# A four-layer attention network on eight cores: loads, norms, feed-forwards and stage ends reordered, biases as fp32r rows, batches of six

**Profile.** One profiled execution on the slowest core, in us unless ns is written; L12 is line 12 of the kernel. 1 busy time (PEld: TensorE's weight loads), 2 busy tenths in 40 slices (PEclk: granted clock), 3 DMA queues, 4 the chain that ended last, 5 costly groups with the idle time before them and its releaser, 6 DMA issues.

```text
span 351.5 us, 7439 instructions; the slowest of 8 cores (341.4 to 351.5 us)
## 1 busy us (share of the span) xinstructions
PE 330.8 (94%) x3036; PEld 253.3 (72%) x3036; DVE 189.6 (54%) x405; ACT 165.5 (47%) x406; POOL 52.0 (15%) x55
## 2 busy tenths in 40 slices
PE   8998999898789999999998998999897999999986
PEld 6565666877767888777866786666677978676665
DVE  0698663352397777766233279763321314977341
ACT  1255668151377766674260243777312011367742
POOL 9280040000200000000098020000124001100000
PEclk9899999999999999999999999999995559999998
DMA  7059910000800000000068700000028600000000
GB/s 203 7 123 342 320 32 2 2 2 0 345 0 1 2 1 0 2 2 1 2 224 160 157 2 0 5 2 3 3 31 128 162 0 0 2 2 2 3 2 6
DMA packets 4411, 20.03 MB, mean 57 GB/s; under 512 B 1856, under 2 KB 2004, under 8 KB 3866
## 3 DMA queue, kind: packets, MB, share of 16 engines
q1 hardware_dynamic: 3248, 18.32, 17.5%
q0 software_dynamic: 832, 1.14, 2.5%
q10 hardware_dynamic: 298, 0.10, 0.2%
HBM read 12.28 MB, written 0.05 MB: 35 GB/s over the span
## 4 chain that ended last, share of the span: by engine, by line
PE 84%; DVE 10%; ACT 3%; issue 2%; DVEq 0%; ACTq 0%
PE PS L499 9%; PE PS L509 9%; PE PS L478 7%; PE PS L1034 7%; PE PS L247 7%; PE PS L1016 5%; PE PS L1001 5%; PE PS L256 5%; PE PS L491 3%; PE PS L268 2%; DVE mx L626 2%; PE PS L319 2%; PE PS L309 2%; DVE mx L1105 2%; PE PS L399 2%
## 5 line engine op out<-in xcount | busy, mean ns | idle before, releaser
L626 DVE TENSOR_REDUCE mx<-PS 128x1 f32<-128x482 f32 (+3 forms) x117 | 71.1, 651 | 17.5 <-PE PS L478 16.8
L595 ACT ACTIVATE PT<-PS 128x400 f32<-128x400 f32 x144 | 62.2, 505 | 17.1 <-PE PS L499 16.0
L478 PE MATMUL PS<-Kcat,Qbd 128*128 128x482 f32 (+1 forms) x108 | 46.5, 449 | 1.4 <-issue 0.7
L499 PE MATMUL PS<-Qbd,Kcat 128*128 128x400 f32 x144 | 46.6, 373 | 0.8 <-ACT Qbd L589 0.8
L247 PE MATMUL PS<-const 128*128 128x112 f32 x244 | 42.6, 309 | 0.6 <-ACT sK L851 0.6
L247 PEld LDWEIGHTS PS<-const 128*128 128x128 f32 x244 | 37.6, 219 | 3.7 <-issue 2.5
L509 PE MATMUL PS<-PT,Vaug 128*32 128x100 f32 (+1 forms) x1152 | 34.7, 253 | 0.0
L509 PEld LDWEIGHTS PS<-PT,Vaug 128*32 128x32 f32 (+1 forms) x1152 | 24.0, 109 | 13.1 <-issue 8.1
L1105 DVE TENSOR_REDUCE mx<-PS 128x1 f32<-128x482 f32 (+3 forms) x39 | 25.1, 656 | 10.8 <-PE PS L1016 10.6
L499 PEld LDWEIGHTS PS<-Qbd,Kcat 128*128 128x128 f32 x144 | 24.9, 182 | 7.4 <-ACT PT L595 4.0
L1066 ACT ACTIVATE P<-PS,shift 128x482 f32<-128x482 f32 (+1 forms) x36 | 23.7, 659 | 11.6 <-DVE shift L1112 11.5
(11 more groups left out here) (213 smaller groups left out, 508.2 us busy)
## 6 DMA issues: line engine op xcount, KB each, us to landing
Kcat<-kh SPq DMA_DIRECT2D x22, 180.5 KB, 4.3
W<-in_w SPq DMA_DIRECT2D x1, 2944.0 KB, 9.6
wc<-in_w1c SPq DMA_DIRECT2D x1, 2688.0 KB, 17.0
ws<-in_w1s SPq DMA_DIRECT2D x1, 2048.0 KB, 8.5
Kcat<-kl SPq DMA_DIRECT2D x11, 180.5 KB, 4.7
W<-in_w SPq DMA_DIRECT2D x1, 1920.0 KB, 7.4
Kleft<-kh POOLq DMA_DIRECT2D x16, 45.1 KB, 4.7
W<-in_w SPq DMA_DIRECT2D x2, 320.0 KB, 6.6
```

The source lines that it names most:

```text
L478: last = pe.matmul(out, Qbd[:, t // 3, q0:q0 + 128], Kcat[:, t // 3, part], start=True, stop=True)
L499: pe.matmul(PS[0:TC[c], 4 + k % 3, 0:GQ], Kcat[:, g, TO[c]:TO[c] + TC[c]], Qbd[:, g, :], start=True, stop=True).then_inc(sem("st"), 1)
L595: act.activation(PT8[0:TC[c], k % RING, :], PS[0:TC[c], 4 + k % 3, 0:GQ], ACT.Exp, scale=S8)\
L626: dve.tensor_reduce(mx8[0:rows8(t), t, k:k + 1], PS[0:rows8(t), i % 3, 0:MC[k]], AX.X, ALU.max)\
```

**Timings so far.**

| what | value |
| --- | --- |
| measured, median of 3 | 351.93 us (351.45 to 357.04) |
| profiled execution | 353.35 us, span of the slowest core (core 6) 351.5 us |
| spans of the eight cores | 341.4 to 351.5 us |
| granted clock, mean of a core | 0.951 (core 6) to 0.995 (core 7, 346.1 us) |
| busy on core 6 | PE 330.8 us (94%), DVE 189.6 (54%), ACT 165.5 (47%), POOL 52.0 (15%) |
| chain of waits, by engine | PE 84%, DVE 10%, ACT 3%, issue 2% |
| exponentials of the three cross8 stages (ACT L595) | 144, mean 505 ns |
| values of the three cross8 stages (PE L509) | 1152 records, 34.7 us |
| warm matmuls (PE L247) | 244 records, 42.6 us |

**Reference program.**

```python
x = L0(x, ctx)          # x (8, 100, 128), ctx (8, 1444, 96)
x = L1(x, ctx); x = L2(x, ctx); x = L3(x, ctx)
# L0: 16 heads of 8:   x + softmax(q k^T / sqrt(8)) v Wo + bo, k and v from ctx (1444 keys)
# L1: x + self-attention(layernorm(x)), 16 heads of 64, 100 keys
#     x + cross-attention(layernorm(x), ctx), 16 heads of 64, 1444 keys
#     x + (lin * gelu(gate)) @ w_ff2 + b_ff2, lin and gate of 512 from layernorm(x)
# L2: self-attention, cross-attention to ctx (16 heads of 8), MLP 128-512-512-128 (relu),
#     each as x = layernorm(x + ...)
# L3: x + causal self-attention, x + cross-attention to ctx (16 heads of 8), x + MLP 128-512-128 (gelu),
#     each on layernorm(x)
```

**Change tried.**

- Biases: the bias rows are copied to an fp32r tile of 128 rows, its value in rows 0 to 4 and its rounding remainder in rows 32 to 36, zeros elsewhere (GpSimd does it once). `bias4`, `self8_bias` and `cross_q_bias` use it; stage 0's query bias stays fp32.
- Turned maxima: `nm_pe` turns an fp32r tile of 98 columns, all zero but the last two, against an fp32r identity.
- Batches of six: six chunks of turned scores, then six of values, instead of three and three; the ring of exponentials has 12 places, before 6.
- Start: the weights come in smaller loads, the third replicated key group follows the first query projection, GpSimd forms the remainders of stage 0's keys from an fp32 copy in SBUF that ScalarE makes, and the warm-up is 9 matmuls of 228 columns, before 11 of 100.
- Self-attention with heads of 64: values, reciprocals, normalization, turning and output projection go in halves or quarters, each with its own wait.
- Cross-attention with heads of 64: the query projection is handed on in halves and its products in six pieces; some of the weighted-value work runs earlier.
- Norms and feed-forwards: key projections and biases change places; more warm matmuls in stages 1 and 2.

```diff
+        rowr = sb("rowr", [128, ROWB["end"]], F32R)
...
-        nm8, nm2 = sb("nm8", [128, QT]), sb("nm2", [128, QT, 2], F32R)
-        nmleft = sb("nmleft", [4 * LEFT, 4, 2])
+        nm8, nm2 = sb("nm8", [128, QT]), sb("nm2", [128, 2], F32R)
+        nmrow = sb("nmrow", [128, 3, 98], F32R)
+        nmleft = sb("nmleft", [4 * LEFT, 4, 98], F32R)
...
-        identR = sb("identR", [S, S], F32R)
+        identR = sb("identR", [128, 128], F32R)
...
-        RING = 6
...
+        RING = 12
...
+        def split_bias(name):
+            return rowr[:, ROWB[name]:ROWB[name] + 128]
+
+        def split_ind(cols):
+            return rowr[:, ROWB["ind"] + cols.start:ROWB["ind"] + cols.stop]
...
-        WARM_START = 11
+        WARM_START = 9
...
         def bias4(pe, name):
 
+            pe.wait_ge(*at("bias_split", 0, 3))
             pe.wait_ge(*tile_free(name))
-            pe.matmul(tile(name, GQ), rowbias(name, 4), ind(4, GQ), start=True, stop=False, skip_group_check=True)
+            pe.matmul(tile(name, GQ), split_bias(name), split_ind(slice(0, GQ)), start=True, stop=False, skip_group_check=True)
...
+            for j in range(4) if n == 0 else ():
+                part = slice(TH * j, TH * (j + 1))
+                pool.wait_ge(*at("kf_done", 0, j + 1))
+                pool.tensor_tensor(kl[:, part], kf[:, part], kh[:, part].bitcast(F32), ALU.subtract).then_inc(sem("kl_done"), 1)
...
-        START = {1: ("k", 0), 2: ("k", 1), 3: ("k", 2), 4: ("k", 3), 5: ("r", 3), 6: ("r", 4), 7: ("r", 5),
-                 8: ("k", 4), 9: ("k", 5), 10: ("k", 6)}
+        START = [("k", 0), ("k", 1), ("k", 2), ("r", 3), ("k", 3), ("r", 4), ("r", 5), None, ("v", 0), ("v", 1), ("v", 2)]
+        START_STEPS = [step for step in START if step]
...
+        def start_pe(pe, step):
+            kind, j = step
+            bank, earlier = start_bank(step), START_STEPS.index(step) - 4
+            if earlier >= 0:
+                pe.wait_ge(*start_gone(START_STEPS[earlier]))
+            if kind == "k":
+                pe.wait_ge(sem("w0k_in"), 16)
+                pe.matmul(PS[:, bank, 0:TH], wcol(0, "k", rows=C + 1), ctxT[:, TH * j:TH * (j + 1)], start=True, stop=True)\
+                  .then_inc(sem("kproj"), 1)
+            elif kind == "r":
+                rep_pe(pe, j)
+            else:
+                pe.wait_ge(sem("w0_in"), 16)
+                values_pe(pe, 0, j, bank)
...
+            if kind == "k":
+                part = slice(TH * j, TH * (j + 1))
+                act.wait_ge(*at("kproj", 0, j + 1))
+                act.activation(kh[:, part], PS[:, bank, 0:TH], ACT.Copy).then_inc(sem("kh_done"), 1)
+                act.activation(kf[:, part], PS[:, bank, 0:TH], ACT.Copy).then_inc(sem("kf_done"), 1)
...
-        BATCH = 3
+        BATCH = 6
...
         def cross_q_bias(pe, n):
             pe.wait_ge(*at("qr_split", n, 0))
             for bank, part in QUERIES:
-                pe.matmul(PS[:, bank, part], rowbias(f"qr{n}", 5), ind(5, GQ + LEFT)[:, part], start=True, stop=False,
+                pe.matmul(PS[:, bank, part], split_bias(f"qr{n}"), split_ind(part), start=True, stop=False,
                           skip_group_check=True)
...
+            if n == 0:
+                pe.matmul(PS[:, 4, 0:S], rowbias("qr0", 5), ind(5, S), start=True, stop=False, skip_group_check=True)
             pe.matmul(PS[:, 4, 0:S], wcol(n, "qr", 0), src[:, :], start=False, stop=True, skip_group_check=True)\
               .then_inc(sem("qr_full"), 1)
+            if n == 0:
+                rep_pe(pe, 2)
+                pe.matmul(PS[:, 3, S:GQ + LEFT], rowbias("qr0", 5), ind(5, GQ + LEFT)[:, S:GQ + LEFT], start=True, stop=False,
+                          skip_group_check=True)
...
-            pe.wait_ge(sem("const_in"), 16)
+            pe.wait_ge(sem("turners"), 2)
             pe.wait_ge(*at("nm_low", n, g + 2))
             pe.wait_ge(*at("nm_left", n, 1))
             pe.wait_ge(*at("nm_split", n, g))
             pe.wait_ge(*at("qr_split", n, 2))
             for j in range(3):
-                pe.matmul(PS[96:98, 3, 128 * j:128 * j + 128], nm2[:, 3 * g + j, :].bitcast(F32), ident, start=True, stop=True)
-            pe.matmul(PS[96:98, 3, GQ - LEFT:GQ], nmleft[:, g, :], left16, start=True, stop=True).then_inc(sem("nmT"), 1)
+                pe.matmul(PS[0:98, 3, 128 * j:128 * j + 128], nmrow[:, j, :], identR[:, :], start=True, stop=True)
+            pe.matmul(PS[0:98, 3, GQ - LEFT:GQ], nmleft[:, g, :], left16R[:, :], start=True, stop=True).then_inc(sem("nmT"), 1)
...
-                if n and i % 2 == 0 and 8 <= i < END[0] + AHEAD:
+                if n and i not in VALUES and (i < 8 or i % 2 == 0) and i < END[0] + AHEAD:
...
-                dve.tensor_copy(nm2[r, t, 0], nm8[r, t]).then_inc(sem("nm_high"), 1)
+                high = nmrow[:, :, 96] if i == 0 else nm2[r, 0:1]
+                dve.tensor_copy(high, nm8[r, t]).then_inc(sem("nm_high"), 1)
...
-            for a in range(2):
-                last = pe.matmul(PS[0:S, 4 + a, :], src[:, :], w1("s", "v", 512 * a, 512 * a + 512), start=True, stop=True)
-            last.then_inc(sem("self_v"), 1)
+            values = (pe.matmul(PS[0:S, 4 + a, :], src[:, :], w1("s", "v", 512 * a, 512 * a + 512), start=True, stop=True)
+                      .then_inc(sem("self_v"), 1) for a in range(2))
+            next(values)
             pe.wait_ge(*at("s_q", 0, 2))
             pe.wait_ge(*at("s_k", 0, 2))
-            for m in range(4):
+            for pair in (0, 2):
                 for i in range(4):
-                    h = head_at(m, i)
-                    r, col = slice(64 * (h % 2), 64 * (h % 2) + 64), h // 2
-                    last = pe.matmul(PS[0:S, m, S * i:S * (i + 1)], sQ[r, col, :], sK[r, col, :], start=True, stop=True,
-                                     skip_group_check=True)
-                last.then_inc(sem("self_scores"), 1)
-            pe.wait_ge(*at("s_v", 0, 1))
+                    for m in (pair, pair + 1):
+                        h = head_at(m, i)
+                        r, col = slice(64 * (h % 2), 64 * (h % 2) + 64), h // 2
+                        last = pe.matmul(PS[0:S, m, S * i:S * (i + 1)], sQ[r, col, :], sK[r, col, :], start=True, stop=True,
+                                         skip_group_check=True)
+                        if i == 3:
+                            last.then_inc(sem("self_scores"), 1)
+                if pair == 0:
+                    next(values)
             pe.wait_ge(*at("s_ones", 0, 1))
             e = D1
-            for m in range(5):
-                if m < 4:
-                    warm(pe, 4 + m, 2 if m == 0 else 1)
-                    pe.wait_ge(*at("self_exp", 0, m + 1))
-                    for i in range(4):
-                        last = pe.transpose(PS[0:S, 4 + m, S * i:S * (i + 1)], sE[:, m, i, :], ident[0:S, 0:S])
-                    last.then_inc(sem("self_turned"), 1)
+            for m in range(4):
+                pe.wait_ge(*at("s_v", 0, min(m + 1, 2)))
+                warm(pe, 4 + m, 2 if m == 0 else 1)
+                pe.wait_ge(*at("self_exp", 0, m + 1))
+                for i in range(4):
+                    last = pe.transpose(PS[0:S, 4 + m, S * i:S * (i + 1)], sE[:, m, i, :], ident[0:S, 0:S])
+                last.then_inc(sem("self_turned"), 1)
                 if m:
-                    pe.wait_ge(*at("self_pt", 0, m))
-                    for i in range(4):
-                        h = head_at(m - 1, i)
-                        last = pe.matmul(PS[0:S, m - 1, (e + 1) * i:(e + 1) * (i + 1)], sPT[:, m - 1, i, :], sV[:, h, 0:e + 1],
-                                         start=True, stop=True)
+                    self_pv_pe(pe, m - 1)
+            self_turn_pe(pe, 0)
+            self_pv_pe(pe, 3)
+            pe.wait_ge(*tile_free("proj1"))
+            pe.wait_ge(*at("self_norm", 0, 3))
+            for i in range(8):
+                if i % 4 == 0:
+                    if i:
+                        self_turn_pe(pe, 1)
+                        warm(pe, 0, 2)
+                    pe.wait_ge(*at("self_oTc", 0, i // 4 + 1))
+                last = pe.matmul(tile("proj1"), w1("s", "o", 128 * i, 128 * i + 128), sOT[:, i, :], start=(i == 0), stop=(i == 7),
+                                 skip_group_check=True)
+            last.then_inc(sem("tile_full"), 1)
+
+        def self_pv_pe(pe, m):
+            e = D1
+            pe.wait_ge(*at("self_pt", 0, m + 1))
+            for i in range(4):
+                h = head_at(m, i)
+                last = pe.matmul(PS[0:S, m, (e + 1) * i:(e + 1) * (i + 1)], sPT[:, m, i, :], sV[:, h, 0:e + 1],
+                                 start=True, stop=True)
             last.then_inc(sem("self_pv"), 1)
-            warm(pe, 4, 3)
-            pe.wait_ge(*at("self_norm", 0, 1))
-            for i in range(8):
-                last = pe.transpose(PS[:, 4 + i // 4, S * (i % 4):S * (i % 4 + 1)], sO[:, 128 * i:128 * i + 128], ident[0:S, 0:S])
+
```

(144 more changed lines are left out.)

144 lines of the change are left out of this document (76 added, 68 removed).

**Estimate beforehand.** TensorE was taken to set the pace, holding 84% of the chain. The terms 5 + 3 + 4 + 3 + 2 + 1.5 + 1.5 summed to 20 us saved, giving 332 us, range 325 to 341.

**Effect.** The edit saved 4.0% of the run time.

The changed kernel takes 338.12 us (median of 4 runs, 336.27 to 338.35). Against the kernel before, run beside it (351.45 to 359.02 us), the ratio is 0.960, 95% interval 0.954 to 0.966. Some executions, whatever the kernel, are slow runs, with a die at a lower clock than the other: ratios and medians from here on leave them out. The profiled execution took 337.97 us; its slowest core spans 335.9 us, the eight span 330.8 to 335.9 (before: 341.4 to 351.5). The forecast was 332, 325 to 341: direction and range held, but the gain was 14 us where the sum said 20.

The account below looks back on a forecast made before the run.

Parts of the forecast that it names:

- The joints: Between the large attention stages: self-attention 2 us, first steps of cross1 and its end 1.5, biases with key projections moved 4.
- self-attention 2: Self-attention: half of the 1.43 us normalization and the waits around it go, counted as 2 us.
- the start and end of the other cross-attention 1.5: Cross1, the cross-attention with heads of 64: its first steps and its end give 1.5 us.
- biases and order 4: Between stages: two biases fall from 1.53 to about 0.4 us, much hidden behind norms; with key projections moved, 4 us.
- Turned maxima in fp32r: Cross-attentions with heads of 8: twelve times 0.5 is 6 us, counted 5, as ScalarE's exponentials limit each stage's last.
- Batches of six: Cross-attentions with heads of 8: 24 of 48 batches go at 0.2 us, counted 3 us, each stage's last third being ScalarE's.
- The start: Ahead of the first unit: one replicated group (1.64 us) leaves the way and VectorE gives up four remainders, 3 us.
- The clock: 274.6 to 296.6 us ran at 0.63; added warm matmuls may hold it, slowest core gains 2 at most, counted 1.5.
- The strongest way to a slower kernel: Less TensorE work drops the clock inside one cross-attention, its 35 us taking some 25 more, about 357 us; slower 0.02.

**Why the prediction was right in direction and range, and too high in the sum.**

The main cause of the gain is that the joints between the large attention stages became shorter. From the layernorms, self-attentions and feed-forwards 8.3 us of work and waits went: 2.4 in the self-attention with heads of 64, 1.3 ahead of its cross-attention, 2.0 in the feed-forward and self-attention behind it, 0.5 behind stage 1, and 2.1 between the fifth and the eighth layernorm (32.4 us in the old kernel with its clock held by nine warm matmuls, 30.3 in the new one on every core). Another 3.1 us on the median core is TensorE's clock, which had fallen there in the old kernel (35.5 on the median core, 41.7 on the slowest). The two later cross-attentions with heads of 8, which hold most of the fp32r and batching work, gave 1.7 us together, and the first one with the start nothing: it ended at 64.0 us in both kernels. Behind the ninth layernorm another 0.9 went, where the clock had fallen on five of the old kernel's cores as well. These are medians over the cores and sum to 14.0. The measured gain is 14 us (351.93 to 338.12), and the mean over the cores, in which the parts add up, went from 346.3 to 332.4.

Point by point, what was forecast and what came:

- **The joints** (self-attention 2, the start and end of the other cross-attention 1.5, biases and order 4) came out: 2.4, 1.3, and 4.6 from the stretches that hold the biases. Only the biases were tested by themselves. The end of the cross-attention with heads of 64 gave 1.1 us on the three cores whose clock stayed up (80.7 us for 81.8) and nothing on the others, which lost it to a lower clock at its start.
- **Turned maxima in fp32r**, forecast 5: with them read as fp32 again the new kernel took 4.5 us more, 342.58, and in stages 1 and 2 each of the four turnings was worth 0.5 us. Right, with two terms off that cancel. Three of them take 0.44 us as fp32r, where they took 0.75 and the forecast had 0.25 with a fourth, smaller one; but the one behind ScalarE's exponentials counted too, so the discount for it was not needed. An estimate from the stretches: with batches of three the second to the fourth turning of a stage gave 1.3 us against the old kernel, and without the added warm matmuls the first gave 0.3, so 1.6 a stage, near 5 in three.
- **Batches of six**, forecast 3, is a step that failed. With batches of three the new kernel took 338.57 us for 338.12, a difference within the scatter of the runs. Up to the fourth group six saves 1.0 us a stage, five switches of 0.2; but behind the last scores two batches of six (2.24 us) stand where a shorter piece stood, and the end of the stage grew from 9.4 to 10.3 us. The forecast counted the switches (24 of 0.2 us, which is 4.8 and not 4.9) and not the drain.
- **The start**, forecast 3, failed as well. The first maximum did come 2.2 us earlier. Then GpSimd, which now splits the bias rows there, held two small VectorE operations for 3.04 and 1.31 us (0.17 and 0.16 without it), TensorE idled 4.6 us and worked at a granted clock of 0.50 for the next five. With that split done later the stretch took 11.6 us instead of 16.0. The kernel as a whole then took 336.1 us, for the split held other operations later and the clock fell there instead on seven cores. The forecast put the split at nothing and gave no reason; the first cross-attention as a whole ended no earlier, at 64.0 us in both kernels.
- **The clock**, forecast 1.5, was sized too small for the median core, 3.1 us. The forecast took the cores' spans, 2 to 10 us apart, for a bound on what the slowest can gain, as if only that one suffered; in fact all eight had a fall between the fifth and the eighth layernorm, of different length. For the slowest core's time alone 1.5 is not refuted: the old kernel with nine warm matmuls took 350.9 us, a ratio of 0.999 (0.994 to 1.004) to the old one.
- **Warm matmuls on the path** were not in the sum. Those that the change added between the first units cost 0.9 us in each of two stages; those around the norms kept the clock up (without them five cores took 31.8 to 33.3 us for 30.3). Without all of them the new kernel took 335.4 us, but most of these 2.75 us lie in the first cross-attention, which they do not touch.

The forecast of 20 us is thus 2.5 too high for the batches, 3 for the start, 1.8 for warm matmuls that it left out, and 1.6 too low for the clock. That leaves 14.3 beside 14 measured, with the clock taken on the median core; that the range held owes something to these errors going both ways.

The strongest way to a slower kernel was named as a fall of the clock inside a cross-attention, because TensorE would have less to do. The clock did fall inside the first one, but from a wait of 4.6 us and not from less work, and it stayed low for 7 us on six cores and 10 on two, not 35.

On the holding of VectorE: two of its operations in the new kernel ended within 0.1 us of a GpSimd operation that had begun just before, whatever their own length of 0.17 us. The Trainium skill, "SBUF — State Buffer", section "Who interferes with whom", says that the two engines share a pair of ports that one instruction takes whole, and that a VectorE operation with two SBUF inputs must wait for a GpSimd one that reads SBUF. The trace agrees (3.04 us beside 3.14). In the run with fp32 biases a VectorE tensor_scalar with a single SBUF tensor to read was held too, behind a GpSimd memset that only writes (4.91 beside 4.91), while the maxima read from PSUM took their 0.66 us beside GpSimd.

On the switches: the first matmul of 128 columns behind a batch of 32-column ones took 0.38 to 0.42 us where it takes 0.18 to 0.22 elsewhere. The Trainium skill, "TensorEngine Tiling (Array Packing)", section "Key Properties", says that changing the tiling mode drains TensorE; the trace agrees, 0.2 us a time.

What stays open: how much of the 2.0 us ahead of stage 1 is the biases alone. With fp32 biases that stretch grew by 7.7 us, but most of it is VectorE held by the memset (4.9) and the lower clock behind it, which the old kernel did not have. A placing of GpSimd's work that collides with nothing was not tried. The halves and quarters of the self-attention, the pieces of the query products and the smaller loads of the start were not undone one by one: their 2.4, 1.3 and 2.2 us are read from the stretches that hold them, and which part of each change brought them is not shown.

**What to carry to other kernels.**

Work moved to an idle GpSimd is not free: see which VectorE operations on SBUF data fall beside it, and how much TensorE waits for them, for two held operations of 0.17 us cost 4.4 us here, the fall of the clock included. A larger batch saves its switches in the middle and adds its drain at the end, so count both. Put a warm matmul only where TensorE would truly wait. In a stage's first units they cost 0.9 us. In the two norms nine of them, 0.11 us each, brought a stretch of 33.9 to 41.7 us down to 32.4 on six of eight cores, yet the time of the slowest core did not move clear of the noise, so look at all cores before and after.

**What the runs showed of the hardware that was not expected.**

- A delay of 0.9 us in one norm became 5.0: the VectorE operation behind it fell 0.07 us behind the start of a GpSimd memset of 4.91 us and ended with it. Order by a few tens of nanoseconds decides such a case.
- After a wait of 4.6 us in which TensorE was busy for 0.49 of 5 us, the granted clock went from 1.00 to 0.50 and stayed there over the next 5 us, 4.8 of them busy; on the eight cores it was low for 7 to 10 us. The Trainium skill, "TensorE: Matmul & The Clock Gate", section "HAM oscillation — how this bites in real kernels", describes such a fall behind a gap in TensorE's work; the trace agrees, on all eight cores.
- The same program lost its clock for very different times on different cores: the stretch between the fifth and the eighth norm of the old kernel took 33.9 to 41.7 us, and 30.3 on all eight in the new one.
